# A graph network kernel: the early aggregate in three float32r passes, bias rows by transfer, and edge masks on GpSimd

## The diff under test

The aggregate of graph 0 takes the three-pass form that graph 1 has, with its own splits on ScalarE and VectorE. The gate products of x move ahead of it on TensorE. The exponentials get four buffers instead of two. The bias rows come already spread, as 128 rows from memory, so the product with ones and its copy go. The low parts of two weight groups move from GpSimd to VectorE, and five more edge masks from VectorE to GpSimd. Half of the store of graph 0 moves to another queue.

```diff
-        row, ones = sb("row", [1, AUG + D + 2]), sb("ones", [1, P])
+
         rows = sb("rows", [P, AUG + D + 2])
...
-        msg = sb("msg", [P, C, D])
+
         msg_high, msg_low = sb("msg_high", [P, C, D], F32R), sb("msg_low", [P, C, D], F32R)
...
-        E, AT = sb("E", [P, 2, N]), sb("AT", [P, C, N])
+        E, AT = sb("E", [P, C, N]), sb("AT", [P, C, N])
...
+        UV_BANK = [B_A] * (G - 1) + [B_D]
...
-            out_rows = out_dram[G - 1].rearrange("(c p) d -> p c d", p=P)
-            for first_chunk, end in ((0, C // 2), (C // 2, C)):
-                sp.wait_ge(s[f"out_done{G - 1}"], end)
-                sp.dma_start(out_rows[:, first_chunk:end, :], out_sb[:, G - 1, first_chunk:end, :]).then_inc(out_stored, 16)
-            sp.wait_ge(out_stored, 16 * 3)
+            for g, first_chunk, end in ((0, 0, C // 2), (G - 1, 0, C // 2), (G - 1, C // 2, C)):
+                sp.wait_ge(s[f"out_done{g}"], end)
+                sp.dma_start(out_dram[g].rearrange("(c p) d -> p c d", p=P)[:, first_chunk:end, :],
+                             out_sb[:, g, first_chunk:end, :]).then_inc(out_stored, 16)
+            sp.wait_ge(out_stored, 16 * 4)
...
-            weights_low("sums")
             fold_gate_biases()
             h_difference(1)
-            weights_low("hh")
             distance_squares(1)
+            edge_mask(0, 0)
+            edge_mask(0, 1)
+            place_sinks()
             edge_mask(1, 1)
-            place_sinks()
+            edge_mask(1, 0)
+            edge_mask(1, 2)
+            edge_mask(1, 3)
             norm_scale(0)
...
-                if i >= 2:
-                    act.wait_ge(s[f"AT_done{(i - 2) % C}"], (i - 2) // C + 1)
-                act.activation(E[:, c % 2, :], (B_A, B_B)[c % 2][:], ACT.Exp).then_inc(s["E_done"], 1)
+                if g:
+                    act.wait_ge(s[f"AT_done{c}"], g)
+                act.activation(E[:, c, :], (B_A, B_B)[c % 2][:], ACT.Exp).then_inc(s["E_done"], 1)
...
-                act.activation(msg_high[:] if g else msg[:], msg_raw[:, :, 0:D], ACT.Relu).then_inc(s["msg_done"], 1)
-
-            def masked_high(c):
-
-                act.wait_ge(s[f"AT_done{c}"], G)
+                act.activation(msg_high[:], msg_raw[:, :, 0:D], ACT.Relu).then_inc(s["msg_done"], 1)
+
+            def masked_high(g, c):
+
+                act.wait_ge(s[f"AT_done{c}"], g + 1)
+                if g:
+                    act.wait_ge(s["nmp_mm"], g)
                 act.activation(AT_high[:, c, :], AT[:, c, :], ACT.Copy).then_inc(s[f"AT_high_done{c}"], 1)
...
+            def load_rows():
+
+                act.dma_start(rows[:], rows_dram).then_inc(rows_loaded, 16)
...
             x_high(0)
             h_out(0)
-            rows_out()
+            load_rows()
             weights_high("near")
             h_difference_high(0)
             shift_x(0)
             weights_high("far")
+            weights_high("sums")
             message_relu(0)
             V_out(0)
             U_out(0)
-            weights_high("sums")
             x_high(1)
+            weights_high("hh")
             exp_dist(0, 0)
             exp_dist(0, 1)
             h_out(1)
+            masked_high(0, 0)
             exp_dist(0, 2)
             exp_dist(0, 3)
-            weights_high("hh")
+            masked_high(0, 1)
             h_odd_high(1)
+            masked_high(0, 2)
+            masked_high(0, 3)
             gate_weights_high()
...
             exp_dist(1, 0)
+            exp_dist(1, 1)
             n_gate(0)
-            exp_dist(1, 1)
             exp_dist(1, 2)
-            masked_high(0)
-            masked_high(1)
+            masked_high(1, 0)
             exp_dist(1, 3)
+            masked_high(1, 1)
             hidden_n(1)
-            masked_high(2)
-            masked_high(3)
+            masked_high(1, 2)
+            masked_high(1, 3)
             leaky(0, 0)
             leaky(0, 1)
             leaky(0, 2)
...
             exp_scores(0, 0)
             exp_scores(0, 1)
             exp_scores(0, 2)
+            exp_scores(0, 3)
             conv_relu(1)
-            exp_scores(0, 3)
             aggregate_out(1)
...
             def messages(g, k):
 
                 dve.wait_ge(s["msg_mm"], 2 * g + k + 1)
-                dve.wait_ge(rows_ready, 1)
-                if g:
-                    dve.wait_ge(s["msg_done"], g)
+                dve.wait_ge(rows_loaded, 16)
+                if g:
+                    dve.wait_ge(s["msg_low_done"], g)
                     dve.wait_ge(s["uv_squares"], g)
...
-            def message_low():
-
-                dve.wait_ge(s["msg_done"], G)
+            def message_low(g):
+
+                dve.wait_ge(s["msg_done"], g + 1)
+                if g:
+                    dve.wait_ge(s["nmp_mm"], g)
                 dve.scalar_tensor_tensor(out=msg_low[:], in0=msg_raw[:, :, 0:D], scalar=0.0, in1=msg_high[:].bitcast(F32),
                                          op0=ALU.max, op1=ALU.subtract).then_inc(s["msg_low_done"], 1)
 
-            def masked_low(c):
-
-                dve.wait_ge(s[f"AT_high_done{c}"], 1)
+            def masked_low(g, c):
+
+                dve.wait_ge(s[f"AT_high_done{c}"], g + 1)
                 dve.tensor_tensor(AT_low[:, c, :], AT[:, c, :], AT_high[:, c, :].bitcast(F32),
                                   ALU.subtract).then_inc(s[f"AT_low_done{c}"], 1)
...
             sum_taps(0)
+            sum_taps(1)
             messages(0, 0)
             messages(0, 1)
-            sum_taps(1)
             distance_terms(0)
             fold_att_const()
-            x_low(0)
             sum_taps(2)
             sum_taps(3)
             h_difference_low(0)
             weights_low("far")
             weights_low("near")
+            message_low(0)
+            weights_low("sums")
+            shared_sum(0)
             messages(1, 0)
-            shared_sum(0)
+            weights_low("hh")
             mask_AT(0, 0)
             mask_AT(0, 1)
+            x_low(0)
             centre_W()
             mask_AT(0, 2)
+            mask_AT(0, 3)
             messages(1, 1)
-            mask_AT(0, 3)
+            conv_sum_up(0)
+            masked_low(0, 0)
+            masked_low(0, 1)
+            masked_low(0, 2)
+            masked_low(0, 3)
+            gate_weights_low()
             distance_terms(1)
-            conv_sum_up(0)
-            edge_mask(0, 3)
-            edge_mask(0, 2)
-            gate_weights_low()
+            conv_low(0)
             h_odd_low(1)
-            conv_low(0)
-            edge_mask(0, 0)
-            edge_mask(0, 1)
             aggregate_low(0)
             h_difference_low(1)
             x_low(1)
-            edge_mask(1, 0)
-            edge_mask(1, 2)
-            edge_mask(1, 3)
-            message_low()
+            edge_mask(0, 2)
+            edge_mask(0, 3)
+            message_low(1)
             n_hidden(0)
             n_sum(0)
             mask_AT(1, 0)
...
             norm_moments(0)
 
             mask_AT(1, 3)
+            masked_low(1, 0)
             z_columns(0)
             norm_shift(0)
             z_rows(0)
-            masked_low(0)
-            masked_low(1)
+            masked_low(1, 1)
+            masked_low(1, 2)
             mask_scores(0, 0)
             mask_scores(0, 1)
             mask_scores(0, 2)
             mask_scores(0, 3)
-            masked_low(2)
+            masked_low(1, 3)
             conv_sum_up(1)
-            masked_low(3)
             conv_low(1)
             aggregate_low(1)
             eps_scaled(0, 0, 4)
...
-                if g:
-                    pe.wait_ge(s["xn_low_done"], g)
                 for c in range(C):
-                    last = pe.transpose(B_A[0:VOFF + KU, c * P:(c + 1) * P], uv[:, c, :], ident[:])
+                    last = pe.transpose(UV_BANK[g][0:VOFF + KU, c * P:(c + 1) * P], uv[:, c, :], ident[:])
                 last.then_inc(s["uv_mm"], 1)
...
             def aggregate(g):
 
-                pe.wait_ge(s["msg_done"], g + 1)
-                pe.wait_ge(s["E_done"], C * g + 3)
+
+                pe.wait_ge(s["msg_low_done"], g + 1)
+                pe.wait_ge(s["E_done"], C * (g + 1))
                 for c in range(C):
-                    pe.wait_ge(s[f"AT_done{c}"], g + 1)
-                    last = pe.matmul(B_A[:], msg[:, c, :], AT[:, c, :], start=c == 0, stop=c == C - 1)
-                last.then_inc(s["nmp_mm"], 1)
-
-            def aggregate_three():
-
-
-                pe.wait_ge(s["msg_low_done"], 1)
-                pe.wait_ge(s["E_done"], C * G)
-                for c in range(C):
-                    pe.wait_ge(s[f"AT_high_done{c}"], 1)
+                    pe.wait_ge(s[f"AT_high_done{c}"], g + 1)
                     pe.matmul(B_A[:], msg_high[:, c, :], AT_high[:, c, :], start=c == 0, stop=False)
                     pe.matmul(B_A[:], msg_low[:, c, :], AT_high[:, c, :], start=False, stop=False)
-                    pe.wait_ge(s[f"AT_low_done{c}"], 1)
```

(51 more changed lines are left out.)

## The computation

```python
def L0(x, mask, ...):                        # conv + message passing + GRU
    h = relu(bn1(conv1(x)))                  # 1 tap
    x_conv = relu(bn2(conv2(h)) + x)         # 17 taps
    s = x @ w_se.T + b_se                    # 3 values a node
    A = exp(-|s_n - s_m|^2) * mask
    x_nmp = A @ relu(x @ w_msg.T + b_msg)    # the aggregate
    gi = concat(x_conv, x_nmp) @ w_ih.T + b_ih
    gh = x @ w_hh.T + b_hh
    return gru(gi, gh, x)
def L1(x, adjs, ...):                        # graph attention with a sink
    z = x @ W.T + bW
    e = leaky_relu(ai(z) + aj(z).T)
    att = softmax(where(adjs > 0, e, -9e15))
    return att @ z
x = layernorm(x + L0(x, adj));  out = layernorm(x + L1(x, adj))
```

## Baseline

| | |
|---|---|
| time | 76.08 us median of 3 (75.6 to 82.31) |
| profiled execution | 75.63 us, its span on the slowest core 73.8 us |
| busy share | TensorE 91%, VectorE 74%, ScalarE 63%, GpSimd 32% |
| granted TensorE clock | 0.978 to 0.996 over the cores |
| waits of TensorE for another engine behind its first instruction | 0.3 us, at L1369 for VectorE's L850 |
| ScalarE's activation that makes the first h (L493) | from 6.52 us, for 0.78 us |

### Profiler output for the unedited kernel

How to read it: one execution, slowest core, us unless ns; L and a number is a source line. 1 busy time by engine, 2 the same in 40 slices (tenths; PEclk the granted TensorE clock), 3 DMA queues, 4 the chain that set the end, 5 groups by cost and what they waited for, 6 DMA issues and landing times.

```text
span 73.8 us, 1437 instructions; the slowest of 8 cores (72.9 to 73.8 us)
## 1 busy us (share of the span) xinstructions
PE 66.9 (91%) x422; PEld 55.4 (75%) x422; DVE 54.9 (74%) x158; ACT 46.2 (63%) x90; POOL 23.8 (32%) x60
## 2 busy tenths in 40 slices
PE   3999999999999999999999999989999999999100
PEld 1343988869994487889999999579999898799000
DVE  5200899709999999959987799963299869999800
ACT  0634596399493690678667199696569299952700
POOL 5162871019998538000004200010000701218800
PEclk9999999999999999999999999999999999999985
DMA  0979999989999800000000000000000000000073
GB/s 0 254 129 229 292 311 327 276 198 371 346 295 246 310 23 0 0 4 0 0 0 9 0 4 0 0 0 0 0 0 9 0 0 4 0 0 0 0 206 78
DMA packets 4633, 7.24 MB, mean 98 GB/s; under 512 B 401, under 2 KB 1810, under 8 KB 4626
## 3 DMA queue, kind: packets, MB, share of 16 engines
q1 hardware_dynamic: 3952, 6.88, 31.7%
q10 hardware_dynamic: 674, 0.27, 1.5%
HBM read 6.63 MB, written 0.52 MB: 97 GB/s over the span
## 4 chain that ended last, share of the span: by engine, by line
PE 77%; DVE 14%; POOL 2%; issue 2%; DVEq 0%
PE bank L1451 10%; PE bank L1216 6%; PE bank L1217 6%; PE bank L1218 6%; PE bank L1512 5%; PE bank L1463 5%; PE bank L1356 5%; PE bank L1438 4%; PE bank L1226 4%; PE bank L1222 4%; PE bank L1223 4%; PE bank L1482 3%; DVE AT_low L850 3%; PE bank L1493 3%; PE bank L1269 3%; DVE attention_space L1080 2%
## 5 line engine op out<-in xcount | busy, mean ns | idle before, releaser
L1216 PE MATMUL bank<-hh,wh 128*128 128x256 f32 x39 | 11.2, 287 | 0.0
L1217 PE MATMUL bank<-hl,wh 128*128 128x256 f32 x39 | 11.0, 282 | 0.0
L1218 PE MATMUL bank<-hh,wl 128*128 128x256 f32 x39 | 11.0, 282 | 0.0
L371 POOL TENSOR_TENSOR rstd<-mv,half_power 128x2 f32<-128x2 f32 (+1 forms) x3 | 2.8, 927 | 18.4 <-DVE mv L931 18.4
L1451 PE MATMUL bank<-z,attention_space 128*128 128x128 f32 x64 | 8.3, 278 | 0.1
L1451 PEld LDWEIGHTS bank<-z,attention_space 128*128 128x128 f32 x64 | 7.6, 192 | 0.5 <-DVE attention_space L1037 0.3
L1217 PEld LDWEIGHTS bank<-hl,wh 128*128 128x128 f32 x39 | 7.4, 189 | 0.2
L1216 PEld LDWEIGHTS bank<-hh,wh 128*128 128x128 f32 x39 | 7.4, 190 | 0.0
L1218 PEld LDWEIGHTS bank<-hh,wl 128*128 128x128 f32 x39 | 7.4, 189 | 0.0
L995 DVE TENSOR_TENSOR AT<-E,adjT 128x512 f32<-128x512 f32 x8 | 7.1, 891 | 0.1
L522 ACT ACTIVATE E<-bank 128x512 f32<-128x512 f32 x8 | 4.6, 587 | 2.4 <-PE bank L1269 1.4
(11 more groups left out here) (167 smaller groups left out, 184.0 us busy)
## 6 DMA issues: line engine op xcount, KB each, us to landing
adjT<-adjT_dram SPq DMA_DIRECT2D x2, 1024.0 KB, 13.6
adj_in<-adj_dram SPq DMA_DIRECT2D x2, 1024.0 KB, 15.5
attention_space<-weights_dram SPq DMA_DIRECT2D x1, 576.0 KB, 7.5
xT<-xT_dram SPq DMA_DIRECT2D x2, 256.0 KB, 5.6
attention_space<-weights_dram SPq DMA_DIRECT2D x2, 256.0 KB, 6.1
gate_w<-weights_dram SPq DMA_DIRECT2D x1, 384.0 KB, 10.8
out_dram<-out_sb ACTq DMA_DIRECT2D x1, 256.0 KB, 2.7
out_dram<-out_sb SPq DMA_DIRECT2D x2, 128.0 KB, 3.2
```

The lines of the kernel that those rows point to most:

```text
L1216: pe.matmul(out, w[0], r[0], start=start, stop=False)
L1217: pe.matmul(out, w[0], r[1], start=False, stop=False)
L1218: return pe.matmul(out, w[1], r[0], start=False, stop=stop)
```

## Timing with the edit

Run time went up by 8.4%.

The kernel became slower: 82.0 to 82.5 us against 75.9 us before, a ratio of 1.084 with a 95% interval of 1.078 to 1.091. (The median of the six runs is 86.1 us, because in five of them two cores ran at a lower granted clock, 0.81 to 0.84, than the others; the ratio leaves such runs out.) The profiled execution took 82.51 us, its span 80.7 us on core 0.

The account below looks back on a forecast made before the run. TensorE was taken to bound the kernel: 76.08 us less 1.4 us of removed work plus 0.6 us of stalls gave 75.3 us, 75.2 us with part of a 0.3 us wait back; 8 times in 10 between 74.1 and 76.5 us.

Parts of the forecast that it names:

- the removed product: On TensorE, the product that spreads the bias rows goes; counted as 0.71 us saved.
- What bounds the kernel: Where the change acts, TensorE sets the time: busy 91% of the span, waiting only 0.3 us for another engine.
- The aggregates: TensorE: early, twelve float32r passes replace 3.43 us, saving 0.65 us; late, earlier low parts may return a 0.3 us wait.
- VectorE's splits: Extra splits ahead of the early aggregate run beside the gate products of x; 0.1 us allowed.
- the landing of the bias rows: Transfer issued behind the first h at 7.30 us, allowed 3 to 4.5 us, so rows arrive at 10.4 to 11.9 us.
- the stall: TensorE waits for a tap sum wanted at 11.8 us, coming at 11.9 to 13.4 us: 0.1 to 1.6 us, likeliest 0.5.
- The way to slower: Bias rows land after 12.5 us, VectorE's order slips over 2 us: about 77.3 us; slower by over 2% had chance 0.1.
- The stall at the early aggregate: In the slower case, the mask's four low parts on the slipped VectorE also stall the early aggregate; within about 77.3 us.

## Looking back

### Why the prediction was wrong

**The main cause.** The bias rows, 131 KB, were transferred in place of being spread by a product; the transfer was issued at 6.62 us and landed 9.4 us later, at 16.0 us. VectorE works in order and stood still for 7.2 us at the message sums that need the rows; the tap sums behind these came late, TensorE waited 6.15 us for them and then worked at a granted clock of 0.50 up to 23.75 us. The products up to 24.84 us took 6.53 us instead of 3.57 us, with a gap of 0.31 us between them. Together that is 9.4 us, less the 0.71 us of the removed product 8.7 us; the traces differ by 8.63 us where the first distances are done, and as the rest of the change gains 1.7 us behind that point, the span is 6.9 us longer. With the product put back and all the rest of the change kept, the kernel took 74.26 us, 1.7% less than before; with the transfer alone in the kernel before it took 84.95 us.

**What bounds the kernel.** The forecast counted TensorE's work and its new waits as what sets the time. That was right; the whole loss is such a wait and the lower clock behind it.

**The aggregates.** The forecast put twelve float32r passes of 0.23 us in place of 3.43 us of float32 products in the early aggregate, a gain of 0.65 us, and up to 0.3 us for a wait in the late one. Both were right: with the product put back the stretch that holds the early aggregate is 0.67 us shorter, and the one with the late aggregate 0.4 us. The gate products of x do cover VectorE's splits, as assumed. The stores, half of one of which went to another queue, had no term in the sum: behind the last attention product the kernel gains 0.8 us, and 0.4 us with the product put back, and no run takes this part alone.

**The step that failed: the landing of the bias rows.** It was put at 3 to 4.5 us behind an issue at 7.30 us, from a transfer of that size that took 3.0 us at the start of the kernel. The issue came 0.7 us sooner, at 6.62 us, and the landing took 9.4 us. The forecast's price holds for a transfer issued when little is queued: issued at 1.2 us, the bias rows took 3.8 us. Issued at 6.62 us, they came into a backlog. SyncE had by then issued the taps, an adjacency and the gate weights, and the DMA issues of before (out<-in, queue, KB, us to landing) show how long such loads took:

```profile
gate_w<-weights_dram SPq DMA_DIRECT2D x1, 384.0 KB, 10.8
...
raw_W<-weights_dram SPq DMA_DIRECT2D x1, 64.0 KB, 10.5
```

The second row, W, was the one to price by: it is smaller than the bias rows, was issued at nearly the same time, and took over three times the 3.0 us. With SyncE's loads from the first adjacency on held back until the rows had landed, these took 4.7 us from the same place. Another engine's queue got past the backlog only in part: a 16 KB transfer on ScalarE's queue took 6.1 to 7.4 us there, although it landed 2.1 to 4.9 us ahead of the gate weights, which SyncE had issued before it on every core. The Trainium skill, in "DMA: Bandwidth & Descriptors" under "Issuing engines are not separate DMA queues", says that transfers started by different engines run on the same 16 DMA engines and interleave. The trace agrees: the load on SyncE's queue sets the landing on ScalarE's, 4.7 or 9.4 us, and the rows landed 2.4 us ahead of gate weights issued before them. The Trainium skill, in "DMA: Bandwidth & Descriptors" under "Queues, rings and completion order", says that each DMA engine takes turns between its queues packet by packet, and that the increment of a semaphore lands only behind every earlier write of its DMA engine, across queues. Taking turns fits a landing ahead of older loads; why 16 packets still needed 6.1 to 7.4 us, and whether the data was there before the semaphore said so, no run here shows.

**The second step that failed: the stall was counted without its clock.** The forecast added a wait of TensorE to the time at its own length. In the wait of 6.15 us the granted clock fell to 0.50, and the products behind it took 6.53 us; with 26 products with zeros put into the wait it stayed at 1.00 and they took 3.56 us. The clock thus cost 3.0 us and made the loss of the wait half as large again. The Trainium skill, in "TensorE: Matmul & The Clock Gate" under "Part 1: The HAM clock gate", says that the array is throttled by default and that activity releases it. The trace agrees so far as the granted clock was 0.50 from 17.0 us, in the wait, and 1.00 again from 24 us on, with TensorE at work from 18.00 us.

**The removed product.** Its 0.71 us was counted as a gain in full. In the kernel after most of it shows: TensorE was ready for the third tap sum at 11.85 us, where before it had begun with it at 12.48 us. But with the transfer issued early, the weights of the first tap sum came later, TensorE waited 0.8 us for that sum on three of the eight cores, and the kernel was no faster than with the product (74.55 and 74.26 us). So neither place of the transfer gave a gain over the product.

**The way to slower.** It was named rightly, as bias rows that land after 12.5 us and hold up VectorE's whole order, but priced at 77.3 us with a small chance. They landed at 16.0 us. By the forecast's own reckoning (the tap sum 1.5 us behind the rows, wanted at 11.8 us) that makes a stall of 5.7 us; 6.15 us was measured, and the lower clock adds 3.0 us. The price missed both. The stall at the early aggregate that was part of it did not come: its twelve passes run without a gap from 33.30 to 36.07 us.

### What to carry to other kernels

Price a transfer by the loads that are in flight with it, not by one of its own size at an idle moment: among large loads even 16 KB took over 6 us here, and another engine's queue got it ahead of older loads but not soon. Small data that an in-order engine needs early is issued first or made on the chip; here issuing it first came out no better than a product of 0.71 us, since the first weights then came later. A wait of 6.15 us on TensorE cost 9.1 us here with what the clock took behind it, so look at the granted clock behind a wait.

### What the runs showed of the hardware that was not expected

A transfer of 16 KB, in 16 packets of 1 KB, took 6.1 to 7.4 us to land beside the loads of another queue, where 131 KB took 7.2 to 9.4 us, or 4.0 to 5.0 us with those loads held back: the size mattered less than the other queue's loads. Both landed ahead of loads that the other queue had been given before them. The granted clock fell to 0.50 in a wait of 6.15 us and stayed there up to 23.75 us, with TensorE at work from 18.00 us, which cost 3.0 us.
